# A selective-scan layer: one lateness table for the work interleaved with the scan becomes two, chosen by chunk

**Trace summary.** How to read it: one execution, slowest core, us unless ns; L and a number is a source line. 1 busy time by engine, 2 the same in 40 slices (tenths; PEclk the granted TensorE clock), 3 DMA queues, 4 the chain that set the end, 5 groups by cost and what they waited for, 6 DMA issues and landing times.

```text
span 3354.3 us, 37298 instructions; the slowest of 8 cores (3341.6 to 3354.3 us)
## 1 busy us (share of the span) xinstructions
PE 2457.3 (73%) x9860; PEld 970.1 (29%) x10048; DVE 2602.0 (78%) x1439; ACT 2177.6 (65%) x2807; POOL 2388.9 (71%) x760
## 2 busy tenths in 40 slices
PE   5995776767777777767777777776677755579999
PEld 3442222322222222222222222222122211124444
DVE  4327888798889988988889998999999999941111
ACT  5555887778777777778777777777566655521111
POOL 9307788777878787877688887887999989931221
PEclk9997888978887888888888889898778866679999
DMA  6864322222231111122332222222211120035554
GB/s 193 243 192 135 101 82 88 70 75 85 85 136 60 63 57 63 63 76 95 111 125 98 88 90 84 88 91 94 96 40 49 38 76 26 19 117 159 154 154 129
DMA packets 179220, 325.92 MB, mean 97 GB/s; under 512 B 79551, under 2 KB 96319, under 8 KB 173896
## 3 DMA queue, kind: packets, MB, share of 16 engines
q1 hardware_dynamic: 179016, 323.53, 30.3%
HBM read 226.87 MB, written 96.61 MB: 96 GB/s over the span
## 4 chain that ended last, share of the span: by engine, by line
PE 32%; DVE 27%; issue 20%; ACT 12%; POOL 5%; DMA 2%; DVEq 1%; ACTq 0%; SPq 0%; POOLq 0%
DVE hb L761 23%; PE psf L1328 7%; PE psf L1134 6%; PE psf L1188 6%; POOL pbf L1383 4%; PE psf L1152 4%; PE psf L1314 3%; ACT psf L980 3%; PE psf L1197 3%; DVE yb L743 2%; DVE dl L734 1%; ACT L980 1%; ACT sp L940 1%; ACT uc L901 1%; ACT lnf L814 1%
## 5 line engine op out<-in xcount | busy, mean ns | idle before, releaser
L1383 POOL TENSOR_TENSOR pbf<-wu,brep 128x2048 bf16<-128x2048 bf16 x512 | 2072.3, 4063 | 263.8 <-DVE hb L761 250.2
L761 DVE TENSOR_TENSOR_SCAN hb<-psf,hst,pbf 128x1024 bf16<-128x1024 f32 x768 | 1740.6, 2329 | 136.8 <-ACT psf L980 109.2
L980 ACT ACTIVATE psf<-dl,aneg 128x1024 f32<-128x1024 f32 x1024 | 1139.2, 1115 | 617.1 <-DVE hb L761 605.1
L1197 PE MATMUL psf<-hb,idb 128*128 128x512 bf16 x1956 | 672.8, 445 | 582.6 <-DVE hb L761 576.1
L761 DVE TENSOR_TENSOR_SCAN hb<-psf,pbf 128x1024 bf16<-128x1024 f32 x256 | 567.1, 2272 | 93.0 <-ACT psf L980 62.2
L1134 PE MATMUL psf<-xh,win 128*128 128x512 bf16 x2048 | 553.3, 428 | 15.6 <-ACT lnf L814 9.0
L1188 PE MATMUL psf<-uc,wdt 128*128 128x512 bf16 x2023 | 534.3, 424 | 20.2 <-ACT wdt L997 18.1
L1197 PEld LDWEIGHTS psf<-hb,idb 128*128 128x128 bf16 x2048 | 179.4, 102 | 988.3 <-issue 876.7
L1370 POOL TENSOR_TENSOR wu<-dl,uc 128x1024 bf16<-128x1024 f32 x64 | 136.0, 2125 | 371.6 <-DVE dl L734 371.6
L1188 PEld LDWEIGHTS psf<-uc,wdt 128*128 128x128 bf16 x2048 | 222.2, 109 | 332.6 <-issue 147.2
L1134 PEld LDWEIGHTS psf<-xh,win 128*128 128x128 bf16 x2048 | 220.1, 109 | 336.4 <-issue 156.6
(11 more groups left out here) (82 smaller groups left out, 1758.9 us busy)
## 6 DMA issues: line engine op xcount, KB each, us to landing
win<-win_sp SPq DMA_DIRECT2D x48, 512.0 KB, 3.7
wdt<-wdt_sp SPq DMA_DIRECT2D x48, 512.0 KB, 3.6
wst<-wz_t SPq DMA_DIRECT2D x40, 512.0 KB, 4.7
sz_sp<-szo SPq DMA_DIRECT2D x128, 128.0 KB, 1.9
brep<-b_sp SPq DMA_DIRECT2D x16, 1024.0 KB, 10.2
szr<-sz_sp SPq DMA_DIRECT2D x64, 256.0 KB, 3.2
yb_sp<-yb SPq DMA_DIRECT2D x64, 256.0 KB, 2.8
brep<-yb_sp SPq DMA_DIRECT2D x32, 512.0 KB, 6.2
```

Of the source, the lines that this page charges most:

```text
L761: h.tensor_tensor_scan(hb[:, m % 8, :], dab[m % 2], pbf[:, m // 2 % 3, s % 2, :], 0.0 if c == 0 else hst[:, j, s:s + 1], ALU.mult, ALU.add ...
L980: h.activation(dab[m % 2], dl[:, q % 2, :], AF.Exp, scale=aneg[:, q % NJ, s:s + 1]).then_inc(a_da, 1)
L1197: x = h.matmul(yps[:, p * HT:(p + 1) * HT], idb[:], hb[:, m % 8, p * HT:(p + 1) * HT], start=False, stop=(s == S - 1))
L1383: h.tensor_tensor(pbf[:, m // 2 % 3], wu[:, q % 2, None, :].broadcast_to([128, 2, TS]), brep[:, 2 * k:2 * k + 2, :], ALU.mult).then_inc(g_ ...
```

**Old kernel.**

- median of 3 runs: 3358.03 us
- lowest: 3357.85 us
- the profiled execution: 3355.82 us
- its span on the slowest core: 3354.3 us
- VectorE busy: 2602.0 us (78%)
- TensorE busy: 2457.3 us (73%)
- GpSimd busy: 2388.9 us (71%)
- ScalarE busy: 2177.6 us (65%)

**Task.**

```python
xz = (_layernorm(xn) * ln_gamma + ln_beta) @ in_proj_w   # -> u, z, 2048 channels each
u  = silu(conv4(u) + conv_b)                           # causal, per channel
Bm = (u @ x_proj_w)[..., 16:]
delta = softplus(u @ dt_proj_w + dt_proj_b)            # 2048 x 2048
# scan over time, 16 states per channel:
h  = h * exp(delta * A) + (u * delta) * Bm;  y = h.sum(states)
s  = ((y + u * D) * silu(z)) @ out_proj_w + xn
g  = silu(tanh(xn @ W1 @ W2 @ W3 + bias))
out = xn + s * g
```

**Modification.**

`LATE` becomes a pair of tuples. Chunks 0 and 1 (c < NCH - 2, with NCH = 4) read the tuple that all chunks read before; chunk 2 reads a new one, which is 0 but for 3 at slot 9 and 1 at slot 10. Chunk 3 has no front work and reads none. In chunk 2 the entries differ in ten slots: 2, 3, 5, 6, 11, 12 and 14 go from 3 to 0, and 4, 7 and 13 from 1 to 0. The semaphore waits and the instructions themselves are the same.

```diff
-LATE = (0, 0, 3, 3, 1, 3, 3, 1, 0, 3, 1, 3, 3, 1, 3, 0)
+LATE = ((0,) * 9 + (3, 1) + (0,) * 5,
+        (0, 0, 3, 3, 1, 3, 3, 1, 0, 3, 1, 3, 3, 1, 3, 0))
...
-        b = LATE[j] if front else 0
+        b = LATE[c < NCH - 2][j] if front else 0
```

**Predicted.** VectorE's row of scans, broken by 64 us of waits, was taken to bound chunk 2. Ten slots coming down from 4.0 to 2.3 us give 17 us, 14 counted: 3344 us, range 3325 to 3361 us.

**Outcome.** New time over old: 0.9976, so close to no change.

The change makes the kernel faster by a quarter of a per cent: the ratio of after to before is 0.9976, with a 95% interval of 0.9967 to 0.9986, over 20 executions of each. On 3358.03 us that is 8 us less (5 to 11), about 3350 us. The profiled execution after took 3356.9 us, with a span of 3355.4 us on its slowest core.

A forecast was written before the change was run, and what follows sets the result against it.

The forecast's parts named there:

- What bounds the stretch: In chunk 2, VectorE's row of scans bounds, broken by 64 us of waits, so at most just under 2% can go.
- The mechanism: In chunk 2, late entries push z's read-outs into the next slot, where the delta projection waits for the bank.
- The size: Ten changed slots of chunk 2 come down from 4.0 to 2.3 us of waits: 17 us, of which 14 counted.
- The 2.3: Idle us of VectorE in a 42 us stretch with early entries, to which the ten changed slots would come down.
- the 4.0: Us of waits put down for each slot of chunk 2: 64 us shared among sixteen slots.
- The two stretches that were read as early and as bad: Two 42 us stretches of chunk 2: early entries idle about 2.3 us, the bad one 7.5 us.
- Softplus, delta and GpSimd one scan earlier: In chunk 2, late entries delay softplus and delta's step (1.21 us) one scan, with GpSimd's product (2.13 us) behind on the chain.
- The strongest way to the other side: Delta projection ahead of y's first product makes TensorE lag; each changed slot of chunk 2 loses 1.5 us, 3373 us in all.

**Why the prediction had the direction and the place right, and the cause and the size wrong.**

**The main cause.** The kernel gained about 8 us (ratio 0.9976) because in three slots of chunk 2 (4, 7 and 13) the delta projection for the next slot moved ahead of y's first product. With the entry of 1 it stood behind that product, which waits for the gate of the slot before; ScalarE waited 4.13 us for the projection in slot 4 on the slowest core, with the next decay behind it, and VectorE's scan started 3.67 us late (2.4 to 3.7 over the eight cores). With only these three entries set to 0 and all the others as before, slots 1 to 15 of the chunk fell by 8.8 us. In the whole change the three gave 8.6 us, seven slots that went from 3 to 0 cost 3.1, and slots 1 to 15 fell by 7.0.

**What bounds the stretch.** It was said that the row of scans on VectorE bounds chunk 2, broken by some 64 us of waits, mostly for ScalarE's decays, and that nothing over 2% can be won there. That held.

**The mechanism.** It was said that the late entries push the read of z into the next slot, where the delta projection has to wait for the bank. This step failed, and the gain that it forecast came for another reason, by luck. In the trace before z had been read 3.4 us before the projection began in slot 4; with the late slots made early alone, the three slots kept their waits (43.44, 44.99 and 42.58 us); and with the late slots kept and only the ones set to 0, the projection did wait 1.20 us for the bank, with no gap in the scans. That a slot with an entry of 3 stands in front of each of the three did not matter; the 1 itself did. An entry of 1 is the worst of the three values. With 0 the projection fills the time in which TensorE waits for the gate; with 3 it also stands behind the gate, but ScalarE comes to read it in step 6; with 1 it stands behind the gate and ScalarE comes in step 4. When ScalarE alone was told to come one step later, the three slots together fell by 4.6 us with TensorE's order unchanged. And slot 10, which the change leaves at 1, kept 44.0 us until it was set to 0, and then took 40.87.

On the place of the wait, the Trainium skill says in "TensorE: Matmul & The Clock Gate", section "Architectural detail", that the queues of ScalarE and VectorE are strictly first in, first out. By that rule an operation that waits holds all that are behind it, the decays too; the trace agrees, with the decay starting at 1858.19 us, after the read that waited until 1856.66 and the conversion behind it.

**The size.** The sum gave each of ten slots the mean wait of 4.0 us and brought all ten down to 2.3, 17 us, of which 14 were counted. The 2.3 was about right; the 4.0 was the mis-sized term. Added up from the idle time in front of every scan, as means of the eight cores, the ten slots waited 2.8 us each before and 2.3 after. Of the 61 us that chunk 2 waited before, 33 stood in the six slots whose entries do not change (9.6 in slot 0, 5.6 in 10, 5.3 in 9, 4.9 in 8, 4.8 in 15 and 2.5 in 1). The two stretches that were read as early and as bad did not show this: the first lies over 17 us of slot 1 (entry 0) and 25 us of slot 2 (entry 3), the second over the end of slot 7 and the start of slot 8, and 5.3 of its 7.5 us are a wait of slot 8, whose entry stays at 0. The mean also hid two kinds among the ten. The seven with an entry of 3 waited 1.81 us each before, less than the 2.2 to 2.5 of an early slot, so they had nothing to give and rose, by 0.34 to 0.70 us, 3.1 together. The three with an entry of 1 had more than was put down for them and gave 8.6. Together with 1.5 us in slots 8 and 15 that makes the 7.0. A list of VectorE's waits by slot, in place of their sum, would have shown both.

**Softplus, delta and GpSimd one scan earlier.** This was counted in favour of the early entries, since the step and GpSimd's product stood on the chain of waits. GpSimd did leave the chain between 1850 and 2010 us, and `delta` stood on it once instead of three times, and it was worth nothing: in chunk 2 VectorE waited for GpSimd once, 4.7 us, in both traces, so a chain that ran through GpSimd there was only as long as the row of scans beside it.

**Why early costs a little.** The seven slots that became early wait in front of other scans: 0.22 to 0.58 us in front of step 9 and 1.95 in front of step 12, where before it was 0.43 and 1.38 in front of steps 12 and 14. In each slot ScalarE leaves its decays once, to read the convolution out with another function table. ScalarE in slot 4 after:

```profile
1877.43 1.28 ACT L902 ACT_TABLE_LOAD   x1
1878.72 1.26 ACT L902 ACTIVATE uc<-psf,prm 128x512 bf16<-128x512 f32 x2
1879.88 1.05 ACT L891 ACTIVATE szo<-zf 128x1024 bf16<-128x1024 f32 x1
1880.95 1.28 ACT L981 ACT_TABLE_LOAD   x1
```

That is 4.8 us from 1877.43 to 1882.23, two scans long, and with two decay buffers the scans run dry behind it. Which of the shifted operations makes it 0.34 us dearer in an early slot was not isolated. The Trainium skill, "ScalarE: Activation LUTs", section "What ACT_TABLE_LOAD costs", gives 1283 ns for a table load; the trace has 1.28 us.

**The strongest way to the other side.** It was said that TensorE, with the projection ahead of y, could fall behind and cost 1.5 us in each changed slot, 15 in all. The sign was right for seven of the ten, but at 0.34 to 0.70 us, and no lag of TensorE shows: on the slowest cores, VectorE's waits for it fell from 7.2 to 1.4 us.

**What stays open.** Slots 8 and 15 have unchanged entries and take one of two or more lengths from core to core (45.6 to 47.1 us for slot 8); their means moved by 0.2 to 0.9 us in every run, and no run isolated why. So the 1.5 us that they gave here may be chance: slot 8 took about 47 us on six cores before and on one after. Slot 15 rose in two of the experiments where it was expected to fall or stay.

**What to carry to other kernels.**

When a row of work is paced by an engine that alternates between the critical operation and reads of another engine's results, list the waits by position in the row before moving anything: the mean over all positions had the gain in the wrong slots. For each such read, ask what the producer itself stands behind at that moment; a producer placed just behind a wait is worse than one placed well before it or read well after it. A wait for a resource counts only if the next operation of the pacing engine starts late behind it.

**What the runs showed of the hardware that was not expected.**

The wait of slot 4 was made longer by TensorE's clock. TensorE before, by windows on core 6 (stretch, length, busy us, instructions, granted clock, DMA share, GB/s):

```profile
1844.20:1849.20 5.00, 0.04 (x1) 0.88 0.01 5
1849.20:1851.00 1.80, 1.79 (x5) 0.50 0.43 110
1851.00:1853.00 2.00, 2.00 (x6) 0.50 0.54 164
1853.00:1855.00 2.00, 2.00 (x6) 0.54 0.00 0
1855.00:1857.00 2.00, 1.95 (x10) 1.00 0.00 0
```

While TensorE idled in front of the gate, the granted clock fell: it averaged 0.88 over these 5 us, is 0.50 (1.2 GHz) from then until about 1855 us, and 1.00 (2.4 GHz) after that. The first half of the projection, which falls into it, took 5.59 us, the second, right behind at 1.00, 3.62. So some 2 us of the 4.13 that ScalarE waited are worked out to be the clock's, by these two durations; no run tested it alone. The Trainium skill, "TensorE: Matmul & The Clock Gate", section "What's actually happening", has these two clock levels, with the lower one after idling; the rows agree. From core to core the wait in front of the scan of step 5 ran from 2.4 to 3.7 us in slot 4 before. On five cores the projection began 7.5 us into the slot. On two of them the granted clock averaged 0.83 over its first half, which took 4.4 us, and the scan waited 2.4 to 2.5 us; on the other three it averaged 0.64 to 0.65, the half took 5.5 to 5.6 us, and the scan waited 3.6 to 3.7. So the clock goes with 1.2 us of the wait there, and most of the wait stands without it.
